# Moving work between the steps of a selective-scan loop, and writing the product of state and C over the C row

## The diff under test

The product of state and C is written over the C row, not over the state. So the scan may overwrite a state once the product is made and the carry saved, and a C row is loaded once its reduction is done. The ring of states shrinks from 5 to 4, the ring of C rows grows from 4 to 6. The SiLU of the next unit moves from step 33 of a unit to step 28, power and scale of the norm from 22 and 28 to 12 and 16; the convolution goes in 20 smaller pieces between steps 5 and 26. Reductions at the head of a group catch up over steps 4, 5 and 6 (7 in the last group) in place of all at step 4. GpSimd still drives 8 steps, at other places; ScalarE and TensorE drive 13 in place of 14. The loads and additions of the forward half and the skip addition get step lists. The square's unused output goes to a part of `xnT`.

```diff
...
 PE_TAPS = TAPS - 1
 
 DECAYS, AHEAD = 4, 3
-RING = 5
-CRING = 4
+RING = 4
+CRING = 6
 LAG = 3
-POOL_STEPS = (2, 4, 18, 20, 34, 40, 50, 52)
-ACT_STEPS = (9, 11, 13, 15, 25, 27, 29, 31, 42, 44, 46, 59, 60, 62)
+POOL_STEPS = (2, 6, 18, 22, 34, 38, 50, 55)
+ACT_STEPS = (9, 11, 13, 15, 25, 27, 29, 41, 43, 46, 59, 61, 63)
 FRONT = 4
 
 START = (1, 1, 1, 2)
-CONV_AT = (5, 8, 10, 13, 21, 24, 26, 29)
+CONV = ((5, 0, (0,)), (6, 0, (1,)), (7, 0, (2,)), (7, 1, (0,)), (8, 1, (1,)), (9, 1, (2,)), (10, 2, (0,)), (11, 2, (1,)),
+        (12, 2, (2,)), (12, 3, (0,)), (13, 3, (1,)), (14, 3, (2,)), (15, 4, (0,)), (16, 4, (1, 2)),
+        (21, 5, (0, 1)), (22, 5, (2,)), (23, 6, (0,)), (24, 6, (1, 2)), (25, 7, (0,)), (26, 7, (1, 2)))
+CONV_TAKEN_AT = (7, 9, 12, 14, 16, 22, 24, 26)
+CONVS_FIRST = 5
+SILU_AT = 28
 TURN_AT = 38
 XDBL_AT = 40
 TURN_B_AT = 49
 XI_AT = (54, 55, 56, 57)
-Z_AT = (58, 61, 63)
+Z_AT = (58, 60, 62)
+SKIP_AT = (12, 28, 43, 63)
+FWD_LOAD_AT = (1, 11, 32, 43)
+FWD_ADD_AT = ((5, 8), (27, 28), (37, 39), (59, 61))
+CATCH_UP_AT = (6, 6, 6, 7)
 
 
 def unit_of(u):
...
             keys += [("turn_dx", CT * u + k, h) for h in (0, 1)]
             keys += [("pre", CT * u + k + 1, h) for h in (0, 1)] if CT * u + k + 1 < GROUPS else []
             if k < 2 and v is not None:
-                keys += [("conv", v, c) for c in range(CT * k, CT * k + CT)]
+                keys += [("conv", v, c) for c in (range(CONVS_FIRST) if k == 0 else range(CONVS_FIRST, 2 * CT))]
             if k == 2:
                 keys += [("turn", q, 0), ("turn", q, 1)] if q is not None else []
                 keys += [("xdbl", v, 0), ("xdbl", v, 1), ("turn_b", v, 0)] if v is not None else []
...
 
     u, j = divmod(s, SPU)
     return len(ACT_STEPS) * u + sum(1 for k in ACT_STEPS if k < j)
+
+
+def carries_until(s):
+
+    u, j = divmod(s, SPU)
+    return (u + 1) // 2 * SPU + (j if u % 2 == 0 else 0) if s > 0 else 0
 
 
 def forward_unit(u):
...
             series_b = sb("series_b", [P, 1])
 
             xb = sb("xb", [P, TT, DM])
-            squares = sb("squares", [P, DM])
             sq = sb("sq", [P, 2, TT])
             rstd = sb("rstd", [P, 2, TT])
             xnT = sb("xnT", [P, KC, T])
...
 
             def x_at(q):
 
-                return state[:, q + 1, :].rearrange("p (t e) -> p t e", e=DM) if q in (1, 2, 3) else xb
+                return state[:, q, :].rearrange("p (t e) -> p t e", e=DM) if q in (1, 2, 3) else xb
 
             def x_here(eng, q):
 
...
                     if s == 0:
                         for m in range(CT):
                             sp.wait_ge(z_stored[m], 48)
-                    wait(sp, hc_ready, s - CRING + 1)
+                    wait(sp, reduced, s - CRING + 1)
                     sp.dma_start(c_sb[:, s % CRING, :], bc_dram[u % 2, 1, j % NS, :].partition_broadcast(P)).then_inc(c_loaded[s % CRING], 16)
 
                 def load_b(s):
...
                         for m in range(3):
                             store_z(3, m)
                     if u > 0 and u + 3 < NCH:
-                        if j == 0:
-                            store_z(u + 3, 1)
-                        if j == 2:
+                        if j == 1:
                             store_z(u + 3, 2)
                     if j == 3 and u + 3 < NCH:
                         store_z(u + 3, 3)
                     if j == 8 and v is not None:
                         load_window(v, 1) if v > 0 else None
-                    if j % NS == 10:
-                        if unit_of(u)[2] and j // NS + 1 < CT:
-                            load_fwd(u, j // NS + 1)
-                        if j // NS + 1 == CT and v is not None and unit_of(v)[2]:
-                            load_fwd(v, 0)
+                    if unit_of(u)[2] and j in FWD_LOAD_AT:
+                        load_fwd(u, FWD_LOAD_AT.index(j))
                     if u + 4 < NCH:
                         for m in range(CT):
                             if j == XI_AT[m] + 3:
                                 store_xi(u + 4, m)
-                        if j == Z_AT[0] + 3:
-                            store_z(u + 4, 0)
+                        for m in (0, 1):
+                            if j == Z_AT[m] + 3:
+                                store_z(u + 4, m)
                     if j == 45 and u + 5 < NCH:
                         load_x(u + 5)
                     if j == 40 and u + 2 < NU:
...
                     if n == 0:
                         wait(pe, y_taken, g)
                     for k in range(TC // P):
-                        last = nc.tensor.matmul(y_ps[:, k * P:(k + 1) * P], state[:, r % RING, k * P:(k + 1) * P], ident[:, :], is_transpose=True,
+                        last = nc.tensor.matmul(y_ps[:, k * P:(k + 1) * P], c_sb[:, r % CRING, k * P:(k + 1) * P], ident[:, :], is_transpose=True,
                                                 start=(n == 0 and k % TT == 0), stop=(n == NS - 1), skip_group_check=True)
                     last.then_inc(reduced, 1)
 
...
                     if o in (2, 3) and g + 1 < GROUPS:
                         pre(g + 1, o - 2)
                     if v is not None:
-                        for c in range(2 * CT):
-                            if 0 <= j - CONV_AT[c] < PE_TAPS:
-                                conv(v, c, (j - CONV_AT[c],))
+                        for p, c, which in CONV:
+                            if j == p:
+                                conv(v, c, which)
                     if q is not None:
                         if j == TURN_AT:
                             turn(q)
...
                     elif not pool_driven(s):
                         spread(u, j, s)
                     pieces(u, j)
-                    o = (s - LAG) % NS
-                    if o == 1 and s > NS:
+                    m, o = divmod(j, NS)
+                    if s >= LAG + 1 and LAG < o <= CATCH_UP_AT[m]:
                         reduce(s - LAG - 1)
-                    if s >= LAG and (o > 0 or s == LAG):
+                    if s >= LAG and (o < LAG or o >= CATCH_UP_AT[m]):
                         reduce(s - LAG)
-                    if unit_of(u)[2] and j % NS in (6, 7):
-                        add_fwd(u, j // NS, j % NS - 6)
-                    if j % NS == 12:
-                        add_skip(CT * u + j // NS)
+                    if unit_of(u)[2] and j in FWD_ADD_AT[m]:
+                        add_fwd(u, m, FWD_ADD_AT[m].index(j))
+                    if j == SKIP_AT[m]:
+                        add_skip(CT * u + m)
 
                 pe.wait_ge(s_ident, 2)
                 turn(0)
...
                     wait(act, rstd_done, q - 1)
                     for t in range(TT):
                         wait(act, sq_done, TT * q + t)
-                        nc.scalar.activation(squares[:, :], x_at(q)[:, t, :], ACT.Square, accum_out=sq[:, q % 2, t:t + 1]).then_inc(sq_done, 1)
+                        nc.scalar.activation(xnT[:, 0, 0:DM], x_at(q)[:, t, :], ACT.Square, accum_out=sq[:, q % 2, t:t + 1]).then_inc(sq_done, 1)
 
                 def scale(q):
 
...
 
                 def unit(u, j, s):
                     v, q, g, o = later(u), front_of(u), CT * u + j // NS, j % NS
-                    if s > 0 and (s - 1) // SPU % 2 == 0 and j not in (34, 35):
+                    if s > 0 and (s - 1) // SPU % 2 == 0 and j not in (SILU_AT + 1, SILU_AT + 2):
                         save_carry(s - 1)
                     if s + 1 < STEPS and pool_driven(s + 1):
                         make_decay_ps(s + 1)
...
                     if s + 2 < STEPS and act_driven(s + 2):
                         scale_dx(s + 2)
                     if q is not None:
-                        if j == 22:
+                        if j == 12:
                             power(q)
-                        if j == 28:
+                        if j == 16:
                             scale(q)
                         if j == TURN_AT:
                             turned(q)
...
                         for m in range(3):
                             if j == Z_AT[m]:
                                 z_taken(q, m)
-                    if j == 33:
+                    if j == SILU_AT:
                         if v is not None:
                             silu_xc(v, (0, 1))
                         if u % 2 == 0:
...
                     if pool_driven(s):
                         dve.wait_ge(decay_ps_ready, pool_until(s + 1))
                         dve.wait_ge(pool_drive_done, pool_until(s + 1))
-                        wait(dve, reduced, s - RING + 1)
-                        if u % 2:
-                            dve.wait_ge(carry_saved, u // 2 * SPU + j + 1)
+                        wait(dve, hc_ready, s - RING + 1)
+                        wait(dve, carry_saved, max(carries_until(s - RING + 1), u // 2 * SPU + j + 1 if u % 2 else 0))
                         nc.vector.tensor_tensor_scan(state[:, s % RING, way], u_ps[s % 2][:, way], decay[:, s % DECAYS, way],
```

(18 more changed lines are left out.)

## The program it belongs to

```python
xn = x * rsqrt(mean(x*x) + EPS) * norm_w
xi, z = split(xn @ in_proj_w.T)
def direction(xi, z):                  # once forward, once on the reversed sequence
    xc = silu(causal_conv4(xi) + conv_b)
    dt, Bm, Cm = split(xc @ xproj_w.T)
    delta = softplus(dt @ dtproj_w.T + dtproj_b)
    h = exp(delta * A) * h + (delta * xc) * Bm     # for every token, channel and state
    y = sum_over_states(h * Cm) + D * xc
    return y * silu(z)
x = layernorm(x + (0.5 * y_f + 0.5 * y_b) @ out_proj_w.T + x)
x = layernorm(x + top2_of_experts(x))
```

## Baseline

| what | value |
|---|---|
| timed runs | 4402.03 us median (4401.07 to 4415.59) |
| profiled execution | 4413.32 us, span 4411.5 us |
| VectorE busy | 3798.9 us (86%) |
| TensorE busy | 3545.5 us (80%) |
| GpSimd busy | 3247.2 us (74%) |
| ScalarE busy | 2735.0 us (62%) |

### Its profile

One profiled execution on the slowest core, in us unless ns is written; L12 is line 12 of the kernel. 1 busy time (PEld: TensorE's weight loads), 2 busy tenths in 40 slices (PEclk: granted clock), 3 DMA queues, 4 the chain that ended last, 5 costly groups with the idle time before them and its releaser, 6 DMA issues. The chain is left out here.

```text
span 4411.5 us, 52021 instructions
## 1 busy us (share of the span) xinstructions
PE 3545.5 (80%) x16960; PEld 2278.5 (52%) x16960; DVE 3798.9 (86%) x3323; ACT 2735.0 (62%) x4802; POOL 3247.2 (74%) x1477
## 2 busy tenths in 40 slices
PE   7878788878787878787878787867687668999998
PEld 3455555555555555555555555545455445555554
DVE  1899998999899999999999999999998985666666
ACT  4677777777777777777777777776777741111110
POOL 0889898989898989898989898989898970000000
PEclk9889888988898999998999899989898878999999
DMA  4566666666666666666666666655565653121110
GB/s 140 177 203 209 208 214 210 216 210 203 203 203 206 215 217 211 213 205 205 203 210 212 217 212 208 208 189 199 193 210 183 207 188 120 58 82 61 57 62 15
DMA packets 342841, 789.99 MB, mean 179 GB/s; under 512 B 32008, under 2 KB 157456, under 8 KB 338480
## 3 DMA queue, kind: packets, MB, share of 16 engines
q1 hardware_dynamic: 342576, 786.80, 53.4%
HBM read 709.10 MB, written 77.59 MB: 178 GB/s over the span
## 5 line engine op out<-in xcount | busy, mean ns | idle before, releaser
L1127 POOL TENSOR_TENSOR state<-state,c_sb 128x1024 f32<-128x1024 f32 x1024 | 2456.4, 2420 | 311.0 <-ACT carry L861 166.6
L587 PEld LDWEIGHTS y_ps<-ident,state 128*128 128x128 f32 x8192 | 1061.4, 155 | 600.1 <-issue 337.1
L587 PE MATMUL y_ps<-ident,state 128*128 128x128 f32 x8192 | 1211.8, 299 | 126.9 <-POOL state L1127 124.7
L847 ACT ACTIVATE decay<-delta,neg_a 128x1024 f32<-128x1024 f32 x896 | 1021.8, 1141 | 369.7 <-DVE state L1041 366.9
L1041 DVE TENSOR_TENSOR_SCAN state<-decay,carry,u_ps 128x1024 f32<-128x1024 f32 x448 | 1044.3, 2342 | 12.4
L1041 DVE TENSOR_TENSOR_SCAN state<-decay,u_ps 128x1024 f32<-128x1024 f32 x448 | 1017.9, 2282 | 12.6
L1017 DVE TENSOR_TENSOR u_ps<-dx,u_ps 128x1024 f32<-128x1024 f32 x672 | 813.4, 1210 | 154.1 <-PE u_ps L549 154.0
L549 PE MATMUL u_ps<-parts,row_sel 128*128 128x512 bf16 x1344 | 452.5, 422 | 267.0 <-DVE state L1041 264.5
L1319 POOL TENSOR_SCALAR rs<-mv 128x4 f32<-128x4 f32 x32 | 7.3, 230 | 733.5 <-DVE mv L1492 733.5
L837 ACT ACTIVATE dxs<-dxT,bT 128x128 f32<-128x128 f32 x1792 | 544.8, 387 | 0.0
L1390 PE MATMUL pE<-w_exp,x1T 128*128 128x512 f32 x1024 | 472.0, 610 | 53.0 <-DVE v L1576 53.0
(11 more groups left out here) (133 smaller groups left out, 3933.7 us busy)
## 6 DMA issues: line engine op xcount, KB each, us to landing
c_sb<-bc_rows SPq DMA_DIRECT2D x1024, 512.0 KB, 4.5
decay<-bc_rows SPq DMA_DIRECT2D x128, 512.0 KB, 3.8
win<-xi_all SPq DMA_DIRECT2D x24, 1030.0 KB, 8.0
xi_all<-io SPq DMA_DIRECT2D x64, 256.0 KB, 4.3
y_half<-ys SPq DMA_DIRECT2D x64, 256.0 KB, 4.7
y_fwd<-y_half SPq DMA_DIRECT2D x64, 256.0 KB, 4.7
y_all<-ys SPq DMA_DIRECT2D x64, 256.0 KB, 4.4
y<-y_all SPq DMA_DIRECT2D x16, 1024.0 KB, 4.9
```

The lines of the kernel that those rows point to most:

```text
L587: last = nc.tensor.matmul(y_ps[:, k * P:(k + 1) * P], state[:, r % RING, k * P:(k + 1) * P], ident[:, :], is_transpose=True, start=(n == 0 ...
L847: nc.scalar.activation(decay[:, s % DECAYS, :], delta[:, g % 2, :], ACT.Exp, scale=neg_a[:, unit_of(u)[2], m, n:n + 1]).then_inc(decay_rea ...
L1127: nc.gpsimd.tensor_tensor(out=state[:, s % RING, :], in0=state[:, s % RING, :], in1=c_sb[:, s % CRING, :], op=ALU.mult).then_inc(hc_ready, 1)
```

## Forecast, written ahead of the run

The prediction took VectorE to bound the loop and summed 4402 - 92 (stall) - 36 (half of other waits) + 19 (extra drives) + 20 (new waits) = 4313 us, with a range of 4265 to 4382 us.

## Measured

The edit saved 3.7% of the run time.

The kernel after takes 4242.96 us (median of four runs, 4236.88 to 4244.71), the kernel before 4401.55 us; the ratio is 0.963, with a 95% interval of 0.9609 to 0.9652.

A forecast was written before the change was run, and what follows sets the result against it.

The forecast's parts named there:

- That the stall would go: Spreading of B at group heads: SiLU at step 28 frees the copy of the turned dx; 15 units times 6.1 us, 92 us.
- 19 us for 16 drives of VectorE: VectorE's drives: one more in each unit, 16 times 1.21 us, counted as a 19 us cost against the gain.
- The half of the other waits: VectorE's other 49 us waiting for B's spread and 23 us for GpSimd: finer pieces and GpSimd's spacing take 36 us.
- Nothing for GpSimd's freed wait: GpSimd's carry wait, up to 166.6 us, goes, but lies beside VectorE's path, paying only through earlier reductions; nothing more counted.
- 20 us for new waits: New waits where ScalarE is held up at step 28 and the scan needs GpSimd's product of four steps earlier: 20 us.
- The fear that four states would tie VectorE to GpSimd: Slower case: every group waits 2.4 us for GpSimd's product, SiLU stall moves to step 29: 4539 us; third of waits: 4436.

## Afterwards

### Why the prediction had the side right and the time too high

**The main cause.** The change took 159 us off a kernel of 4402 us, about 125 us in the scan stage and 35 us in the experts' stage. The largest part of the scan stage's is one stall per unit: the SiLU of the next unit, with a table load of 1.28 us on either side, stood on ScalarE where a group begins, the copy of the turned dx came late behind it, TensorE waited for the copy with all later spreads of B behind it, and VectorE, which bounds the stage, waited about 6.1 us in each of 15 units, 92 us in all. The kernel after has no such wait. With the SiLU at step 28 and step 31's drive moved from ScalarE to VectorE, and nothing else but what the earlier SiLU needs, the kernel before went from 4404 to 4303 us: 64 us in the scan stage, the rest in the experts' loop. Of the other 61 us of the scan stage, 36 us came with the product over the C row, its rings and the spread reductions (32 us by the medians), and 24 us with the other new places of drives, loads and additions. With the SiLU alone put back to step 33, the kernel after took 4311.8 us, 71 us more in the scan stage.

**That the stall would go: right in sum, wrong in its reason.** The prediction said that with the SiLU at step 28 the copy no longer queues behind it and the decays are made in time, and counted 92 us for that. The long waits did go, all 92 us. The move alone, made in the kernel before, changed nothing (4404.9 against 4404.1 us): ScalarE's next debt after the SiLU was then its drive of step 31, and VectorE waited 78.7 us for it in 15 waits. With that one step given back to ScalarE in the kernel after, the same 78.7 us came back. The prediction took the missing drive only as a cost, 19 us for 16 drives of VectorE; these cost 18.5 us of busy time, as forecast, and bought 78.7 us of waits.

**The half of the other waits: too small.** Of the 72 us of VectorE's other waits in the scan stage, 49 us ahead of its drives and 23 us for GpSimd's drives, the prediction gave back half, 36 us. Ahead of its drives 13.3 us are left and for GpSimd's drives 7.7 us: 36 + 15 = 51 us are gone. Its short waits for GpSimd inside the softplus, 7.3 us, and for a reduction, 2.8 us, which the prediction had not counted, went to nothing. That is 61 us, not 36.

**Nothing for GpSimd's freed wait: a term left out.** The prediction called GpSimd's 166.6 us of waits for the carry beside the path and counted nothing. With the product written over the state again, the old rings and the reductions bunched as before, the kernel after took 4274.6 us, 32 us more, in many waits of at most 1.5 us. Part of this is in the 61 us above. In that trace the scan stage is 36 us longer: VectorE is idle for 24 us more and busy for 12 us more, 5 us of these in its softplus operation (134.8 against 129.5 us). Which of the three parts brings it, and where the other 7 us of busy time come from, stays open.

**20 us for new waits: did not come.** No wait longer than 1.1 us is left to VectorE from 130 to 3450 us. Each decay is made three steps ahead, so those for steps 29 to 31 stand ahead of the SiLU of step 28. The fear that four states would tie VectorE to GpSimd, with 4436 to 4539 us, showed in none of the three kernels with four states: VectorE has no wait for the product of an earlier step in their lists. By these terms the scan stage gives 92 + 61 - 18.5 = 135 us. The two traces agree: VectorE's idle time in the scan stage fell by 154 us, from 313.5 to 159.1 us, and its busy time rose by 22 us, from 3307.2 to 3329.1 us, together 132 us.

**The experts' stage: a whole term not seen.** The prediction put it at nothing. No line of it was changed, and yet it became about 35 us shorter: before, VectorE stood 4.8 us at the jump back of the experts' loop in five passes, and TensorE 6.5 us behind it, where 1.7 us are usual, and after each stop the granted clock fell to its lower level (0.51 to 0.54 for some 7 to 10 us). Over the five passes that is 25 us of standing and 14 us of slower matmuls; over the whole stage, where other stretches differ by up to 5 us, 34 to 38 us are left. With 30 idle instructions put at the head of VectorE's program and no other edit, the kernel before went from 4404.1 to 4368.9 us, and the stops and the 22 packets of instructions fetched in that stretch were gone. The change lengthens VectorE's program ahead of the loop by 524 instructions, its new waits and drives, and by that luck moves the loop to a place where its jump costs nothing. Without this term the change would stand at about 4278 us, inside the range of 4265 to 4382 us. The time was missed by 70 us, half by this term and half by the scan stage, which gave about 125 us where the terms had summed to 89 us; either half alone would have left the time inside the range. This was the one that the prediction put at nothing without a reason.

The stop fits what the Trainium skill tells in "Runtime: NRT & Kernel Launch", section "Instruction fetch mechanics": for most engines instructions come in blocks of 256 and two blocks are held, and a taken branch to a place outside of them has to fetch first. The traces agree as far as they go: the stop comes with packets of instructions and goes with them. The loop has 349 instructions, counted in the traces from one jump to the next. By an estimate from these figures of the Trainium skill's "Runtime: NRT & Kernel Launch", a loop of this length fits into two blocks when it begins at most 163 instructions into a block. VectorE's instructions recorded ahead of the loop, modulo 256, number 183, 187 and 187 in the three kernels with stops and 199, 199, 203, 203 and 217 in the five without. Where a block begins in this count is not known; any place from 188 to 199 makes all eight fit. So the rule is not contradicted, and no more; no run tried the far edge.

### What to carry to other kernels

Before a long piece is moved on an engine that works in order, list what that engine owes in the steps after it: moving the SiLU alone gave 0 us, because a drive for the third step behind it waited in its place, and moving both gave 64 us. When two kernels are compared, cut the profile into stages and compare the untouched ones too: here 35 of 159 us came from where a loop lay in the instruction stream, and would have been booked to the edit. An idle gap put down to "issue" right at a loop's jump is worth a trial with some idle instructions ahead of the loop.

### What the runs showed of the hardware that was not expected

The jump back of a loop in VectorE's program stopped it for 4.8 us in two kernels, for 2.06 and 1.34 us in a third, and not at all in five. Where 30 idle instructions ahead of it were the only change, it went away. The whole execution fetched 141 to 145 packets on that instruction queue with the stops and 115 to 120 without. A stop of VectorE cost more than its own length: TensorE stood 6.5 us behind it, its granted clock then fell to the lower level, and four matmuls took 3.78 us in place of 1.98 us. One step more or less in a list of drives (16 instructions in all) was enough to switch it: 752.8 and 782.2 us for the same experts' stage.
